# A new order for the end of the attention and the first half of the mixture, and two norms scaled by ScalarE

**Profile.** The page is one execution under the profiler, slowest core; times in us unless marked ns, Lnnn a source line. Parts: engine busy times, 40 slices in busy tenths (PEclk is TensorE's granted clock), DMA queues, the critical chain, the costliest instruction groups (busy, mean ns, idle before and its releaser), DMA issues.

```text
span 252.9 us, 4935 instructions
## 1 busy us (share of the span) xinstructions
PE 228.3 (90%) x1718; PEld 186.3 (74%) x1718; DVE 171.6 (68%) x486; ACT 138.3 (55%) x440; POOL 76.3 (30%) x116
## 2 busy tenths in 40 slices
PE   0877999999999989899999998899799897989995
PEld 0554488898898866678888886677688686867884
DVE  2788999436451487675777666786787797786553
ACT  2476773564483667876766767756562323623220
POOL 4123584001210037354655534243443013000000
PEclk9999999999999999999999999999979999999999
DMA  6980000000000600000000000002000000000101
GB/s 215 370 324 1 3 0 1 3 0 0 3 0 0 187 3 1 4 3 0 3 0 1 3 1 3 0 3 95 3 0 1 3 0 0 3 1 0 41 3 41
DMA packets 3084, 8.36 MB, mean 33 GB/s; under 512 B 610, under 2 KB 1012, under 8 KB 3060
## 3 DMA queue, kind: packets, MB, share of 16 engines
q1 hardware_dynamic: 2772, 7.72, 8.6%
q10 hardware_dynamic: 288, 0.33, 0.4%
HBM read 7.52 MB, written 0.52 MB: 32 GB/s over the span
## 4 chain that ended last, share of the span: by engine, by line
PE 61%; DVE 21%; ACT 8%; issue 5%; POOL 3%; DMA 1%; DVEq 0%; POOLq 0%; ACTq 0%
PE bank L656 9%; PE bank L483 8%; PE bank L485 7%; PE bank L484 7%; PE bank L737 5%; PE bank L710 4%; PE bank L701 4%; PE bank L818 3%; PE bank L724 3%; DVE stats L1223 3%; ACT ctx L1103 2%; DVE kT L1570 2%; DVE xh L1238 2%; DVE kT L1564 1%; POOL rstd L370 1%
## 5 line engine op out<-in xcount | busy, mean ns | idle before, releaser
L941 ACT ACTIVATE tiles<-bank 128x512 f32<-128x512 f32 x34 | 20.8, 612 | 25.3 <-PE bank L485 21.0
L1455 DVE COPY turned_raw<-bank 128x512 f32<-128x512 f32 x32 | 22.0, 687 | 18.1 <-PE bank L710 17.8
L370 POOL TENSOR_TENSOR rstd<-ve,mhalf 128x4 f32<-128x4 f32 x12 | 12.2, 1017 | 56.3 <-DVE ve L1228 56.3
L1115 ACT ACTIVATE kT<-bank,cols 128x512 f32<-128x512 f32 x18 | 12.4, 687 | 29.3 <-PE bank L485 29.3
L483 PE MATMUL bank<-turned,ups 128*128 128x512 f32 x60 | 28.3, 472 | 0.0
L1058 ACT ACTIVATE tiles<-bank,cols 128x512 f32<-128x512 f32 x24 | 16.5, 688 | 20.5 <-PE bank L485 20.2
L656 PE MATMUL bank<-w,tiles 128*128 128x128 f32 x192 | 25.5, 277 | 0.0
L656 PEld LDWEIGHTS bank<-w,tiles 128*128 128x128 f32 x192 | 24.3, 191 | 1.7 <-issue 0.2
L485 PE MATMUL bank<-turned,ups 128*128 128x512 f32 x60 | 23.7, 394 | 0.0
L484 PE MATMUL bank<-turned,ups 128*128 128x512 f32 x60 | 23.5, 392 | 0.0
L1103 ACT ACTIVATE tiles<-bank,nm 128x128 f32<-128x128 f32 x64 | 22.4, 378 | 0.1
(11 more groups left out here) (227 smaller groups left out, 526.8 us busy)
## 6 DMA issues: line engine op xcount, KB each, us to landing
ups_raw<-in_we SPq DMA_DIRECT2D x2, 576.0 KB, 4.7
ups_raw<-in_w SPq DMA_DIRECT2D x1, 768.0 KB, 8.8
w<-in_w SPq DMA_DIRECT2D x1, 768.0 KB, 11.2
late_raw<-in_we SPq DMA_DIRECT2D x1, 576.0 KB, 3.7
xr<-in_x SPq DMA_DIRECT2D x2, 256.0 KB, 4.0
ctx<-in_ctx SPq DMA_DIRECT2D x1, 512.0 KB, 5.7
late_raw<-in_wkT SPq DMA_DIRECT2D x1, 512.0 KB, 6.5
ups_raw<-in_wvT SPq DMA_DIRECT2D x1, 512.0 KB, 9.2
```

Of the source, the lines that this page charges most:

```text
L941: return act.activation(dst, src, ACT.Copy, **kw)
L1455: dve.tensor_copy(pT[s % 2][r], bank[4][:, :]).then_inc(pT_sb, 1)
```

**Old kernel.**

| what | value |
|---|---|
| time, median of 3 runs (lowest to highest) | 253.83 us (253.75 to 253.85) |
| the profiled execution: its time, its span | 254.81 us, 252.9 us |
| TensorE (PE) matmul busy | 228.3 us, 90% of the span |
| VectorE (DVE) busy | 171.6 us, 68% |
| ScalarE (ACT) busy | 138.3 us, 55% |
| GpSimd (POOL) busy | 76.3 us, 30% |
| chain that ended last, by engine | PE 61%, DVE 21%, ACT 8%, issue 5%, POOL 3% |
| PE busy of 5 us, from 200, 210 and 225 us | 4.13, 3.63, 3.39 us |
| granted TensorE clock, 184 to 190 us | 0.72 |
| granted TensorE clock, each 5 us from 190 to 245 us | 1.00 |

**Reference program.**

```python
x = x + tanh(g_xattn[0]) * window_attention(layernorm(x), ctx)
x = x + tanh(g_ffn[0]) * two_way_mlp(layernorm(x))
x = x + tanh(g_xattn[1]) * cross_attention(layernorm(x), ctx)
x = x + tanh(g_ffn[1]) * mixture(layernorm(x))

def cross_attention(x, context):          # 16 heads of 64, one null key and value per head
    ...
    attn = softmax(sim, axis=-1)
    out = einsum('bhij,bhjd->bhid', attn, v)
    out = out.transpose(0, 2, 1, 3).reshape(b, n, h * d) @ Wo
    return (out - mu) * rsqrt(var + 1e-6) * lno_s + lno_b

def mixture(x):                           # 16 experts of 64, top 2, from the 2 best of 4 groups
    probs = softmax(x @ gate_w.T)
    idx = top2(probs + gate_b, kept in the 2 best groups)
    weights = probs at idx
    h = silu(x @ We1 + be1) * (x @ We3 + be3)
    y = sum over the chosen experts of weights * (h @ We2 + be2)
    z = silu(x @ ws1 + bs1) * (x @ ws3 + bs3) @ ws2 + bs2
    return y + z
```

**Modification.** Six things change together. `CB_BANK` alternates the spread weights of tiles 1 to 8 between banks 4 and 7. VectorE's sums of the last step but one stand ahead of group 0's gate, and the gate's exponential on ScalarE stands behind the last step's exponentials. ScalarE instead of VectorE makes the last step's two copies of turned probabilities and the copy of group 1's null probabilities. For group 1 ScalarE applies mean and spread of the output norm and of the mixture's norm (scale `rstd`, bias `-mean*rstd`, which VectorE makes in `shifted`), and VectorE then multiplies by the gain and adds the residual in two operations on 512 columns. TensorE's transposes of group 1's mixture rows stand behind the spread and down products of iteration 5. In iteration 10 the down product of tile 8 stands ahead of the transposes of group 1's weights, and the up products of tile 11 right behind them.

```diff
 UNITS = {**{k: [("k", k)] for k in range(6)}, **{k: [("v", k - 6)] for k in range(6, 13)},
          13: [("k", 6), ("v", 7)], 14: [("k", 7)]}
-CB_BANK = {1: 4, 2: 4, 3: 7, 4: 4, 5: 7, 6: 4, 7: 7, 8: 4, **{m: 4 for m in range(10, 18)}}
+CB_BANK = {1: 4, 2: 7, 3: 4, 4: 7, 5: 4, 6: 7, 7: 4, 8: 7, **{m: 4 for m in range(10, 18)}}
 UNITS_ACT = (2, 3, 11, 12, 13, 14)
...
         pb = sb("pb", [P, GB, EXPERTS])
         sc = sb("sc", [P, GB, EXPERTS])
+        nb = sb("nb", [P, 2, GB])
         g4 = sb("g4", [P, GB])
...
         out_done, o_full, o_read, o_norm = sem("out_done"), sem("o_full"), sem("o_read"), sem("o_norm")
         xb_ready, x3_ready = sem("xb_ready"), sem("x3_ready")
+        nb_ready, zn_ready = sem("nb_ready"), sem("zn_ready")
         ex_ready, comb_ready = sem("ex_ready"), sem("comb_ready")
...
                     if earlier:
                         pe.wait_ge(g_raw, expert_tiles(earlier[-1]))
-                    if m == 3:
+                    if m == 2:
                         pe.wait_ge(o_read, 2)
...
             pe.wait_ge(pT_sb, 2 * STEPS)
             for m in range(1, 20):
-                if 3 <= m < 18:
+                if 3 <= m < 18 and m != 11:
                     moe_up(m)
                 if m == 1:
                     moe_up(2)
-                if m == 5:
-                    moe_rows(1)
                 if m == 6:
                     moe_logits(1)
                 if m == 10:
+                    moe_down(8)
                     moe_weights(1)
-                    moe_down(8)
+                    moe_up(11)
                 if m < 18:
                     moe_spread_weights(m)
                 if m in (2, 11):
-                    pe.wait_ge(*((oT_sb, STEPS) if m == 2 else (g_raw, expert_tiles(7))))
+                    pe.wait_ge(*((oT_sb, STEPS) if m == 2 else (g_raw, expert_tiles(8))))
                 if m == 11:
...
                 if m >= 2 and m != 10:
                     moe_down(m - 2)
+                if m == 5:
+                    moe_rows(1)
                 if m in (4, 13):
...
                 act.wait_ge(*((out_done, STEPS) if g else (o_full, 1)))
                 copy(z[g], b4(7)).then_inc(o_read, 1)
+
+            def rows_of_second(b):
+                return xr[:, GB + b, :]
+
+            def normed(n, src, dst, k, event):
+                act.wait_ge(nb_ready, n + 1)
+                for b in range(GB):
+                    last = act.activation(dst(b), src(b), ACT.Identity, scale=rstd[:, k, b:b + 1], bias=nb[:, n, b:b + 1])
+                last.then_inc(*event)
+
+            def last_probs_copy(r):
+                s = STEPS - 1
+                act.wait_ge(pT_full, 2 * s + r + 1)
+                act.wait_ge(av_full, s - 1)
+                copy(pT[s % 2][r], bank[4][:, :]).then_inc(pT_sb, 1)
...
                 if 1 <= k <= STEPS:
                     probabilities(k - 1)
+                if k == STEPS:
+                    act.wait_ge(misc_read, misc_uses("lg_0"))
+                    act.activation(ex[:, :, :], sh[:, :, :], ACT.Exp).then_inc(ex_ready, 1)
                 if k >= 3:
...
                     act.wait_ge(misc_full, misc_uses("x3_0"))
                     copy(x3T[0][0], bank[5][:, :]).then_inc(x3_hi, 1)
-                if k == 15:
-                    act.wait_ge(misc_read, misc_uses("lg_0"))
-                    act.activation(ex[:, :, :], sh[:, :, :], ACT.Exp).then_inc(ex_ready, 1)
+                if k == STEPS + 1:
+                    last_probs_copy(0)
+                    last_probs_copy(1)
                 if k >= 16:
...
                     act.wait_ge(ld["moe"], 32)
                     high((we1s, we3s)[m], (we1raw, we3raw)[m], slice(3 * third, 3 * third + 3), (we_hi, 1))
+            act.wait_ge(misc_full, misc_uses("p0_1"))
+            copy(p0T, bank[5][0:HEADS, :]).then_inc(misc_read, 1)
             attended_out(STEPS - 1)
...
                 if 2 <= m < 18:
                     silu(m)
+                if m == 3:
+                    normed(0, lambda b: z[1][:, b, :], lambda b: z[1][:, b, :], 0, (zn_ready, 1))
                 if m == 5:
+                    normed(1, rows_of_second, lambda b: xh[1][:, b, :], 1, (xh_ready, 1))
                     act.wait_ge(misc_full, misc_uses("x3_1"))
...
                 last.then_inc(x3_ready, 1)
...
+            def shifted(n):
+                k = norms[1] % 2
+                norms[1] += 1
+                dve.wait_ge(rstd_ready, norms[1])
+                dve.scalar_tensor_tensor(nb[:, n, :], mv[:, k, :, 0], -1.0, rstd[:, k, :], op0=ALU.mult,
+                                         op1=ALU.mult).then_inc(nb_ready, 1)
+
+            def output_gained():
+                dve.wait_ge(zn_ready, 1)
+                dve.wait_ge(xb_ready, 2)
+                link(dve.tensor_tensor(z[1], z[1], rep(st[:, :], GB), op=ALU.mult))
+                dve.tensor_tensor(xr[:, GRP[1], :], z[1], xb[1][:, :, :], op=ALU.add).then_inc(x3_ready, 1)
+
             def moe_spread(g):
...
                 second_out("k", s)
             for k in range(AHEAD, STEPS + 2):
-                if 2 <= k < STEPS + 1:
+                if 2 <= k < STEPS:
                     sums(k - 2)
...
                 if k == 16:
                     gate_probs(0)
-                if k >= 2:
+                if 2 <= k < STEPS + 1:
                     probs_copy(k - 2, 0)
...
                 if k == 17:
                     gate_lower(0)
-                if k >= 2:
+                if 2 <= k < STEPS + 1:
                     probs_copy(k - 2, 1)
...
                     moe_rows(0)
                 if k == 15:
+                    sums(STEPS - 2)
                     gate_start(0)
...
                     sums(STEPS - 1)
                     gate_groups(0)
-            null_probs(1)
             gate_experts(0)
...
                     output_spread(1)
                 if m == 2:
-                    output_scaled(1)
+                    shifted(0)
                 if m == 3:
+                    output_gained()
                     moe_spread(1)
                 if m == 4:
-                    moe_scaled(1)
+                    shifted(1)
                 if m == 5:
```

**Effect.** New time over old: 0.9945, so faster.

The changed kernel takes 252.59 us (252.44 to 252.68, 6 runs) against 253.80 us for the kernel before in the same series: a ratio of 0.9945, 95% interval 0.9931 to 0.996. It is faster by 1.2 us. The forecast was 3.9 us.

What follows compares the result with a forecast made beforehand. From about 182 to 229 us TensorE's nearly full queue sets the end. Closed pauses, 1.0 us at the attention's end plus 3.85 us in the mixture, less 0.9 us, net 3.9 us: 249.9 us, range 248.0 to 252.0 us.

Steps and rivals of the forecast that it cites:

- mixture part: In the mixture: TensorE pauses of 3.85 us filled by moved products, with 0.9 us taken back as a new wait.
- The end is set by TensorE's queue, which stops only where VectorE's chain has not yet delivered: From about 182 to 229 us: TensorE's queue is nearly full, so the gain is its closed pauses less those VectorE reopens.
- With the sums ahead of the gate the 1.03 us pause closes, 1.0 us gained here: Attention's end: transposes stop waiting 1.03 us for GpSimd's division; counted 1.0 us, as the gate's late exponential may delay a copy.
- The moved products fill 3.85 us of pauses in the mixture: Mixture: pauses of 0.87, 1.37, 1.11 and 0.50 us close without added TensorE work, together 3.85 us.
- Four ScalarE operations cost up to 1.5 us; I take back 0.9 us as a new wait: Norms behind ScalarE's SiLU: the chain shortens less, so an estimated 0.9 us returns waiting for rows or gate's weights.

**Why the prediction was right in its direction and wrong in its size.**

The change gained 1.2 us of the 3.9 us forecast. The main cause is that its mixture part, counted at 2.95 us (3.85 us of pauses filled, less 0.9 us), brought nothing by itself: with the attention's end put back and all else of the change kept, the kernel took 253.77 us in its runs at full clock, where the kernel before took 253.81 us. The new order moved TensorE's waits more than it removed them. By the traces the whole change closed or cut pauses of 1.03, 0.87, 0.86 (1.11 to 0.25), 0.50 and 0.30 us, 3.56 us in all, and opened 1.17 us at the attention's end, 1.17 us ahead of tile 11's spread and 0.39 us more ahead of the rows (1.37 to 1.76), 2.73 us in all. Three further edits of the changed kernel, one against each of these three waits, gave 0.67 us (VectorE's gate of group 0 put behind the copies), 0.89 us (tile 9's down product put ahead of tile 11's spread) and 0.66 us (the mixture's norm put back on VectorE), and all three at once 2.29 us: 250.30 us. That this is close to the forecast of 249.9 us is luck and does not bear the forecast out: two of the edits are new orders that the change did not have, and the third takes the rows' wait to 1.04 us, below the 1.37 us of before.

- **"The end is set by TensorE's queue, which stops only where VectorE's chain has not yet delivered": right, though in the changed kernel the longest wait, ahead of the rows, is for ScalarE.** In the kernel with these three edits the sum of TensorE's waits fell from 5.1 to 2.8 us and the time by 2.29 us.

- **"With the sums ahead of the gate the 1.03 us pause closes, 1.0 us gained here": the pause closed, and one of 1.17 us opened two groups of products later.** The prediction named the reason, the gate's exponential behind step 15's, and gave it next to no price (1.0 us for a pause of 1.03 us). VectorE, which takes its instructions in order, sat 1.36 us in front of the gate's first operation with a copy for TensorE behind it. With VectorE's gate operations put behind the copies the kernel took 251.92 us instead of 252.59 us. That the whole 1.2 us hangs on the attention's end, near the 1.0 us counted there, is luck: it did not come as the closed pause, whose place the new one took.

- **"The moved products fill 3.85 us of pauses in the mixture": this step failed.** The pauses closed and others opened, and the mixture's part as a whole brought nothing (253.77 against 253.81 us). One of its pieces has a price of its own, the mixture's norm on ScalarE: with it taken back from the changed kernel 0.66 us came back. If it costs as much under the old attention's end, the other pieces together are worth some 0.7 us of the 3.85 us; that is an estimate, and no run shows it. Behind the gate's weights of group 1 there is a fixed sequence: transposes, ScalarE's and VectorE's halves of the copy, tile 10's spread, VectorE's product that frees bank 4, tile 11's spread. From the operation that makes the weights to tile 11's spread it took 4.09 us in the kernel before (226.46 to 230.55 us) and 4.03 us in the changed one (224.24 to 228.27 us, where the spread stands behind the 1.17 us pause). The two ends before, and the first of them after:

```profile
226.46 0.22 DVE L1549 SCALAR_TENSOR_TENSOR comb<-msr,pb 128x64 f32<-128x64 f32 x1
...
230.55 0.41 PE L807 MATMUL bank<-cTs,selr 128*128 128x512 f32 x1
```

```profile
224.24 0.23 DVE L1588 SCALAR_TENSOR_TENSOR comb<-msr,pb 128x64 f32<-128x64 f32 x1
```

  TensorE's up products of tile 11 fill one hole in it or another: with them put back between the two spreads the pause stood ahead of tile 10's spread, 1.39 us, and the time was 252.60 us, unchanged. What shortens the time is work that comes after the sequence and can be drawn into it. With tile 9's down product drawn in, the kernel took 251.70 us.

- **"Four ScalarE operations cost up to 1.5 us; I take back 0.9 us as a new wait": the direction was right, the term was too small.** By the traces the new waits are 2.73 us, and only 0.39 us of that stands ahead of the rows. The four operations took 1.65 us, with VectorE's small shift operation in front, where VectorE's own four took 1.11 us. For the first norm this was hidden, since VectorE did tile 3's products meanwhile: from the end of the power to the next statistics it took 3.94 us before (203.32 to 207.26 us) and 3.60 us after (201.53 to 205.13 us). For the second norm VectorE likewise did a tile's products meanwhile (208.10 to 209.64 us), but nothing came of it, since TensorE waited for the normed rows themselves: 1.42 us from the power's end to the rows' norm (209.84 to 211.26 us) became 2.16 us (207.71 to 209.87 us). The power and VectorE's norm before, and the power after, behind which ScalarE's norm starts at 208.22 us:

```profile
208.83 1.01 POOL L370 TENSOR_TENSOR rstd<-ve,mhalf 128x4 f32<-128x4 f32 x1 [5.51 <-DVE ve L1228]
...
210.15 1.11 DVE L1238 TENSOR_SCALAR xh<-xr,mv,rstd 128x128 f32<-128x128 f32 x4
```

```profile
206.70 1.01 POOL L372 TENSOR_TENSOR rstd<-ve,mhalf 128x4 f32<-128x4 f32 x1 [5.17 <-DVE ve L1254]
```

  With that norm alone back on VectorE the kernel took 251.93 us.
  The Trainium skill, "ScalarE: Activation LUTs", section "What ACT_TABLE_LOAD costs", gives an operation 186 ns and 0.833 ns per column, 93 ns more for each operand read through a pointer, and an overlap of 93 ns back to back. By that page an estimate for four operations of 128 columns with two such operands is 0.48 + 3 x 0.39 = 1.64 us; the trace's 1.65 us agrees.

- **The trace behind the pauses was one at the lower clock.** They were read from a trace whose TensorE ran at a lower clock between 184 and 188 us, and whose own time, 254.81 us, stood 1 us above the median. A lead read from the two traces behind that point, 1.78 us at the first norm's statistics, is 0.83 us once the 0.95 us between the medians of the runs at either clock (254.76 and 253.81 us) is taken off. No trace shows the old order at full clock, so how long its pauses are there is not known.

What stays open: of the pieces at the attention's end no run moved one alone, so how the 1.2 us divides among the earlier sums, the copies on ScalarE and the gate's earlier weights is not shown, nor what that end gives with the old mixture. By the traces the 0.30 us wait for group 0's weights is gone. And with the attention's end put back, tile 11's spread waited 1.52 us instead of 1.17 us behind the same instructions, which the trace does not explain; so up to 0.35 us of the 1.2 us may belong to how the pieces fall together.

**What to carry to other kernels.**

A pause on a nearly full engine is worth its length only if the chain that ends it gets shorter, or if work from behind the chain is drawn into it; shuffling work within the chain moves the pause and leaves the time. When an operation is moved to a later place in an in-order queue, price what stands behind it in the next engine's queue: one exponential moved behind eight others held VectorE for 1.36 us, with a copy for TensorE behind it. Moving a short operation to an engine with idle time pays where the next step of the chain needs the old engine, which is then free earlier; it costs the hop and the slower operation where another engine waits for the moved result itself.

**What the runs showed of the hardware.**

TensorE's granted clock fell in some executions of one order of instructions and in none of another. The window from 184 to 186 us of the kernel before (busy time of each engine, with the granted clock as the third number from the end), then that of the changed kernel:

```profile
184.00:186.00 2.00, 2.00 (x11) 2.00 (x10) 1.93 (x7) 1.98 (x10) 0.77 (x2) 0.50 0.00 0
```

```profile
184.00:186.00 2.00, 0.83 (x7) 0.69 (x6) 1.83 (x10) 1.25 (x1) 0.00 (x0) 1.00 0.00 0
```

In the trace of before the clock was 0.50 from 184 to 186 us, the lower of its two levels (1.2 GHz), behind twelve products of 16 columns, sixteen of 128 columns and the 1.03 us pause; eight products that take 1.06 us at full clock took 1.91 us. Of 29 runs with the attention's old end in the first set (17 of the kernel before, 12 with the end put back) ten show a mean clock of 0.991 to 0.993 and the rest 0.998 or more; of 32 runs of kernels with the new end none is under 0.998, though the changed kernel pauses for 1.17 us at 184 us. Which difference decides was not tried.

Some small VectorE operations stretch while GpSimd works on a large tile: with the gate behind the copies, an operation of 32 columns took 1.33 us beside GpSimd's 1.28 us addition and ended within 0.1 us of it (189.51 and 189.46 us), and it takes 0.18 us in the changed kernel, where GpSimd stands idle. A reciprocal of 4 columns beside GpSimd's division in the same trace took 0.18 us, so not all of them do. The Trainium skill, "GPSIMD Engine Reference", section "1. Specifications", says that VectorE and GpSimd share their SBUF interfaces, with contention when a VectorE instruction has two SBUF inputs; the stretched operation has two such inputs, the reciprocal one, and both rows agree.
